# Mamba stage: another order of TensorE's products within a step, and the evacuation of B, C and dt over three states

**Profile.** The page is one execution under the profiler, slowest core; times in us unless marked ns, Lnnn a source line. Parts: engine busy times, 40 slices in busy tenths (PEclk is TensorE's granted clock), DMA queues, the critical chain, the costliest instruction groups (busy, mean ns, idle before and its releaser), DMA issues. The chain is left out here.

```text
span 4987.1 us, 64084 instructions
## 1 busy us (share of the span) xinstructions
PE 4330.3 (87%) x18792; PEld 2720.4 (55%) x18792; DVE 3601.4 (72%) x4593; ACT 3104.4 (62%) x7020; POOL 2957.4 (59%) x2190
## 2 busy tenths in 40 slices
PE   6888888888888888777776989999999899999998
PEld 3444444444444444555553656666666366666663
DVE  4988889898988999988885655555555355555563
ACT  5666666666666666667664546666655366666553
POOL 4888888888888888888884334344423033444330
PEclk8999999999999999999987999999999999999999
DMA  4333334333333333333331000000000000000000
GB/s 148 133 124 129 125 128 136 127 128 128 128 135 128 128 129 132 132 134 133 133 133 59 1 15 1 1 1 0 1 7 17 15 1 0 0 0 0 7 0 17
DMA packets 88465, 360.94 MB, mean 72 GB/s; under 512 B 11425, under 2 KB 18497, under 8 KB 88225
## 3 DMA queue, kind: packets, MB, share of 16 engines
q1 hardware_dynamic: 88224, 358.23, 20.2%
HBM read 353.47 MB, written 4.72 MB: 72 GB/s over the span
## 5 line engine op out<-in xcount | busy, mean ns | idle before, releaser
L242 PE MATMUL banks<-st,ident 128*128 128x320 f32 (+1 forms) x4096 | 1347.8, 462 | 476.3 <-DVE st L475 385.7
L551 POOL TENSOR_TENSOR dbu<-dtx,Bb 128x640 f32<-128x640 f32 x1024 | 1555.5, 1548 | 0.1
L242 PEld LDWEIGHTS banks<-st,ident 128*128 128x128 f32 x4096 | 800.2, 205 | 948.7 <-DVE st L475 556.8
L384 ACT ACTIVATE banks<-dt,aneg 128x320 f32<-128x320 f32 x2048 | 999.7, 521 | 461.0 <-DVE st L475 432.1
L467 DVE TENSOR_TENSOR_SCAN banks<-banks,dbu 128x641 f32<-128x641 f32 x768 | 1143.7, 1489 | 196.4 <-ACT banks L384 164.0
L1255 POOL TENSOR_TENSOR pb_s<-pb_s,rc_s 128x512 f32<-128x512 f32 x512 | 522.1, 1041 | 787.5 <-DVE rc_s L1212 787.5
L1206 DVE TENSOR_REDUCE nmx_s<-banks 128x2 f32<-128x512 f32 x512 | 329.9, 686 | 530.2 <-PE banks L1034 530.2
L475 DVE TENSOR_TENSOR st<-banks,Cb 128x640 f32<-128x640 f32 (+1 forms) x768 | 606.6, 790 | 57.9 <-DVE banks L467 0.5
L1149 ACT ACTIVATE pb_s<-banks,nmx_s 128x256 f32<-128x256 f32 x1024 | 471.7, 473 | 249.5 <-DVE nmx_s L1206 249.3
L559 POOL TENSOR_TENSOR st<-st,Cb 128x640 f32<-128x640 f32 (+1 forms) x256 | 377.1, 1473 | 266.6 <-DVE st L467 265.9
L939 POOL TENSOR_TENSOR pb_x<-pb_x,rc_x 128x1024 f32<-128x1024 f32 x96 | 182.7, 1903 | 375.2 <-DVE rc_x L886 375.2
(11 more groups left out here) (146 smaller groups left out, 6399.5 us busy)
## 6 DMA issues: line engine op xcount, KB each, us to landing
Bb<-scratch SPq DMA_DIRECT2D x256, 640.0 KB, 3.8
Cb<-scratch SPq DMA_DIRECT2D x256, 640.0 KB, 3.8
scratch<-bcf SPq DMA_DIRECT2D x64, 40.0 KB, 3.4
hT<-in_xT SPq DMA_DIRECT2D x1, 2048.0 KB, 8.9
cwb<-in_cw SPq DMA_DIRECT2D x8, 256.0 KB
out_xT<-hT SPq DMA_DIRECT2D x8, 256.0 KB, 2.1
wi<-in_wi SPq DMA_DIRECT2D x4, 256.0 KB
weights<-in_L_qT SPq DMA_DIRECT2D x1, 512.0 KB, 3.9
```

Source lines behind the costliest of these rows:

```text
L242: mm = pe.matmul(PY[:, h, used(n):TOK], ident[:], STH[i % RING][:, h, used(n):TOK], start=False, stop=(i == NS - 1))
L384: e = a(DAH[i % 2][:, h, :TOK], dt[n % 2][:, h, :], ACT.Exp, scale=aneg[layer(n) % 2][:, h, i:i + 1])
L551: gp.tensor_tensor(DBUH[i % RING][:, :, :TOK], dtx[n % 2][:], bcast(Bb[i // CHUNK][:, i % CHUNK, :], 1, HALF), ALU.mult).then_inc(s["dbu"], 1)
```

**Starting point.**

- median of 3 runs: 4989.89 us (4987.56 to 4990.7)
- the profiled execution: 4988.88 us, span 4987.1 us
- busy share of the span: PE 87%, PEld 55%, DVE 72%, ACT 62%, POOL 59%
- scans on VectorE (L467, to PSUM and to SBUF): 1143.7 + 380.0 us busy, idle just before them 196.4 + 7.2 us
- VectorE's products with C (L475): 606.6 us busy, 57.9 us idle before
- decays on ScalarE (L384): 999.7 us busy, 461.0 us idle before
- sums on TensorE (L242): 1347.8 us busy, 476.3 us idle before

**Computes.**

```python
def mamba_block(x, ip_w, cw, cb, xp_w, dtp_w, dtp_b, A_log, Dp, op_w):
    xz = jnp.einsum('bsd,ed->bse', x, ip_w)
    xi, z = jnp.split(xz, 2, axis=-1)
    ...
    xi = jax.nn.silu(conv.transpose(0, 2, 1))
    xdbl = jnp.einsum('bse,fe->bsf', xi, xp_w)
    dt, Bm, Cm = jnp.split(xdbl, [DR_, DR_ + DS_], axis=-1)
    dt = jax.nn.softplus(jnp.einsum('bsr,er->bse', dt, dtp_w) + dtp_b)
    A = -jnp.exp(A_log)
    dA = jnp.exp(dt[..., None] * A)
    dBu = dt[..., None] * Bm[:, :, None, :] * xi[..., None]
    def step(h, t):
        da, dbu, c = t
        h = da * h + dbu
        return (h, jnp.einsum('bes,bs->be', h, c))
    ...
    y = ys.transpose(1, 0, 2) + xi * Dp
    y = y * jax.nn.silu(z)
    return jnp.einsum('bse,de->bsd', y, op_w)
for l in range(L_):
    h = h + mamba_block(rmsnorm(h, norm_w[l]), ...)
```

**Modification.** TensorE's queue: both z products of the next step move from ahead of the sums of states 1 and 2 to the step's start, ahead of D's products. The products for B, C and the first half of dt move from ahead of the sum of state 10 to ahead of the sum of state 9 (behind the rare wdt products of a new layer, which stay ahead of that sum). ScalarE's queue: the evacuation of B and C moves from slot 11 to slot 10; the first half of dt stays in slot 11, the second in slot 12. No work is added or removed.

```diff
--- before.py
+++ after.py
@@ -258,14 +258,12 @@
 
                 more, far = n + 1 < STEPS, n + 2 < STEPS
                 return {
-                    0: lambda: dx_mm(n),
-                    1: lambda: z_mm(n + 1, 0) if more else None,
-                    2: lambda: z_mm(n + 1, 1) if more else None,
+                    0: lambda: (z_mm(n + 1, 0) if more else None, z_mm(n + 1, 1) if more else None, dx_mm(n)),
                     3: lambda: ms(n + 2) if far else None,
                     4: lambda: out_mm(n - 1) if n else None,
                     6: lambda: xi_mm(n + 2, 0) if far else None,
                     7: lambda: xi_mm(n + 2, 1) if far else None,
-                    10: lambda: (bc_mm(n + 2), dt_mm(n + 2, 0)) if far else None,
+                    9: lambda: (bc_mm(n + 2), dt_mm(n + 2, 0)) if far else None,
                     11: lambda: dt_mm(n + 2, 1) if far else None,
                 }
 
@@ -284,11 +282,11 @@
             for n in range(STEPS):
                 todo = before(n)
                 for i in range(NS):
-                    if i in todo:
-                        todo[i]()
                     if i == 9 and new_layer(n):
                         pe.wait_ge(s["silu"], (n + 2) * 2 + 2)
                         wdt_mm(new_layer(n))
+                    if i in todo:
+                        todo[i]()
                     y_mm(n, i)
             out_mm(STEPS - 1)
 
@@ -397,7 +395,8 @@
                     6: lambda: squares(n + 1, (3,)) if more else None,
                     7: lambda: lead(n + 1) if more else None,
                     8: lambda: silus(n + 2 if far else None, n + 1) if more else None,
-                    11: lambda: (bc_ev(n + 2), spread(n + 2, 0)) if far else None,
+                    10: lambda: bc_ev(n + 2) if far else None,
+                    11: lambda: spread(n + 2, 0) if far else None,
                     12: lambda: spread(n + 2, 1) if far else None,
                     13: lambda: decay_of_dt(n + 2) if far else None,
                     14: lambda: squares(n + 2, (0,)) if far else None,
```

**Effect.** The edit saved 0.89% of the run time.

With the change the kernel takes 4945.95 us (median of 4 runs, 4941.97 to 4947.0) against 4990.3 us: a ratio of 0.9911, 95% interval 0.9896 to 0.9926, 44 us less. The profiled execution's span went from 4987.1 to 4945.2 us, busy times stayed: DVE 3596.4 us against 3601.4. So the time was won from waits, not from work. From the first scan of the first step to the first of the last one the trace shows 2585.9 us before and 2544.9 us after: nearly all of it lies in the mamba steps, 0.65 us each.

A forecast was written before the change was run, and what follows sets the result against it. The prediction took VectorE to set the time in the 64 mamba steps, leaving only its few waits for ScalarE to win. It summed 0.8 us x 63 steps to 50 us, giving 4940 us, range 4898 to 4976.

The forecast's parts named there:

- z's copies ahead of the exponentials in ScalarE's queue: At a step's start, ScalarE's copy of z waits 3.03 us, holding back state 3's exponentials; with z moved, this wait goes.
- A scan of state 3 that waits 1.66 us a step: At a step's start: of 1.66 us about 0.8 are kept; the norm comes only 0.6 to 1 us sooner, delaying scan 5.
- the low stretch: TensorE's granted clock of 0.62 in the gap before D's products, assumed to stay low as long after the change.
- The forecast's other case: TensorE keeps its clock at the step's start: the gain nears 1.4 us a step, 4902 us.
- The reverse case: TensorE's clock stays low longer, the norm comes 0.3 us later than before: 5009 us over 63 steps; slower had chance 0.05.
- Earlier products and evacuation of B, C and dt: At scans 13 and 14: a sooner scan 13 only waits longer at 14 for GpSimd; gain 0 to 0.1 us.

**Why the prediction was right.**

The forecast was 4940 us in a range of 4898 to 4976, 50 us less than before; measured were 4945.95 us, 44.3 less. The mechanism it named, z's copies ahead of the exponentials in ScalarE's queue, is the one that the runs show. That its size came so close is partly luck: it priced the step from one example, and left out a loss at the gate.

**The main cause: the z products no longer hold back the exponentials of state 3.** ScalarE works through its queue in order; a copy of z waited there for a product that stood behind the gate, D's product and the sum of state 0, with the decay of state 3 behind it. With z's products at the step's head and nothing else changed the kernel took 4947.74 us, 41.8 of the 44.3 us. The waits of scans 3 and 4 for ScalarE, 62.7 us in 59 steps before, are gone, with z's products moved alone as with the whole change.

**A scan of state 3 that waits 1.66 us a step, of which 0.8 us are kept while the rest becomes a wait of the scan of state 5: right in kind, off in its terms.** The 1.66 us came from one step. Scan 3 waits so long only in the steps with a low clock behind the gate, 32 of 59; the mean of what the change removes at scans 3 and 4 is 1.06 us. Of that the scan of state 5 took back 0.23 us (it waits 0.52 us a step, and waited 0.29 before), where 0.9 was forecast. The gate took 0.42 us more, which the forecast did not have. The net at the step's start is 0.41 us of listed waits; with the waits of states 13 and 14 and the overlap that no wait lists, the whole step became 0.65 us shorter, where 0.8 was forecast. Errors of both signs met in that sum.

**Missed: the gate pays.** Waits of the gate (VectorE's product of the finished sums with z, early in the next step) for the sum of state 15 grew from 15.2 to 39.9 us in 59 steps, 0.42 us a step. In 41 of these steps that sum is late, as in one step of the trace: granted clock 0.63, its four matrix products in 2.50 us instead of 1.34. The forecast let the low stretch begin with TensorE's work behind that sum; it had moved ahead, so that 41 steps have the low clock in the 2.5 us before the gate, where 21 had it. A filled-gap version of the changed kernel shows the clock to be the cause of these waits: with small extra products in TensorE's gaps the clock stays at 1.00, the gate's waits fall to 1.2 us and the kernel takes 4901.97 us. The forecast's other case, "if TensorE keeps its clock the kernel takes 4902 us", is met by this in its number, though not in its reasoning: it let the norm come sooner and so spare the scan of state 5 its wait, for 1.4 us a step in all. In the run the gate's wait goes, while scan 5 still waits 30.4 us in 59 steps (30.6 without the extra products).

**The reverse case, a longer low stretch that makes the norm 0.3 us later than before, and 5009 us, did not come.** The order wins at the full clock too: with TensorE's gaps filled in both kernels, before takes 4935.73 us and after 4901.97, 0.54 us a step. There the old order's loss lies at the scans of states 3 to 5, not at state 3 alone. Filling the gaps gains 53.8 us in the old order and 44.0 in the new one. Read so, about 34 of the 44 us are the order's own and about 10 come from a lower price of the clock. The Trainium skill ("TensorE: Matmul & The Clock Gate", Part 1: What's actually happening) says that the gate sets the clock by how busy the array has been recently, and that 1.2 GHz is the state without activity. By that, the runs agree: more work in the gaps, and no low stretch.

**Earlier products and evacuation of B, C and dt gain 0 to 0.1 us a step: right, and for the reason given.** The waits of scans 13 and 14 went from 96.7 to 89.6 us in 59 steps, 0.12 us a step; their main releaser changed from ScalarE to GpSimd, which works without a gap from the end of log1p (VectorE's three operations for the softplus) to the dbu of state 14 (the forecast called that one the last; the dbu of state 15 follows it at once). Added to the moved z products this part brought 1.8 us. With GpSimd's softplus one state later, so that the dbu of state 13 was ready, the same part brought 24.3 us (5016.68 to 4992.37), though both kernels were slower than with softplus in its old place. Alone on the old order it brought 15.7 us, more than this account gives: there fewer steps had the low clock behind the gate (scan 3 late in 13 of 59 steps instead of 32). Why the low stretches fall where they do in each order was not worked out.

**What to carry to other kernels.**

In an in-order queue ask what stands behind each wait: a copy nobody needs yet cost this kernel over 40 us because the decay of the next scan stood behind it. Count a wait over many steps before you price it: about one step in two had a wait like the 1.66 us, and where the granted clock goes up and down the steps come in kinds (40.75, 41.3 and 42.45 us were the commonest before the change). Look at busy time as well as at waits: with GpSimd's softplus later, VectorE waited less and the kernel took 46 us longer. And where TensorE has gaps, small products that nobody reads can be cheaper than the low clock: here they gained 44.0 us, as much again as the change.

**What the runs showed of the hardware.**

- TensorE with 19 extra products a step in its gaps is faster on its critical work: the granted clock over 2000 us went from 0.93 to 1.00, the time from 4945.95 to 4901.97 us. The products went with start and stop off into unread columns of a PSUM bank whose sum was open.
- VectorE's log1p operations, whose two operands both lie in SBUF, slow down when GpSimd is at work. The second and third of them take 853 ns each on the mean while GpSimd waits and 1454 ns when it has another dbu to do: then mostly the second takes 2.04 us and the third 0.82. The first, which meets a dbu in nearly every step, takes 1632. VectorE's product with C, of the same size but with one operand in PSUM, never takes more than 0.83 us in either kernel, also beside a dbu. The Trainium skill ("SBUF — State Buffer", Who interferes with whom) says that a VectorE instruction with two SBUF inputs contends with a GpSimd instruction that reads SBUF, and that the one that starts first blocks the other. The trace agrees: the pair took 2.90 us where GpSimd's third dbu ran until 1218.85, and 1.69 us where GpSimd stood idle. That third dbu, begun while the first log1p operation ran, took 2.12 us itself instead of 1.54, and the second log1p operation ended 0.68 us behind it. So GpSimd's idle 2.48 us ahead of softplus was no waste; filling it cost 46 us.
